# Three stages in one program: the last 15 of G's products inside attention's prologue, the MLP's first pair under attention's last batch

**Profiler page.** The page is one execution under the profiler, slowest core; times in us unless marked ns, Lnnn a source line. Parts: engine busy times, 40 slices in busy tenths (PEclk is TensorE's granted clock), DMA queues, the critical chain, the costliest instruction groups (busy, mean ns, idle before and its releaser), DMA issues. The chain is left out here.

```text
span 1387.5 us, 33319 instructions
## 1 busy us (share of the span) xinstructions
PE 1263.5 (91%) x11703; PEld 716.5 (52%) x11703; DVE 1032.2 (74%) x2358; ACT 888.2 (64%) x1761; POOL 299.5 (22%) x342
## 2 busy tenths in 40 slices
PE   7799757999999999999999998559999999999997
PEld 3688424555555555555555554324444444444443
DVE  4578447988999999999899897336676667666672
ACT  4567226877877878778778777435555555655652
POOL 1357311211121122112112210001212121212111
PEclk9999858999999999999999999859999999999999
DMA  7521021232232332322322312211111211121111
GB/s 173 132 60 48 25 69 46 74 113 81 88 110 66 103 99 69 111 93 74 111 84 83 112 63 79 67 37 43 43 43 43 84 42 42 42 75 50 42 43 35
DMA packets 71153, 100.43 MB, mean 72 GB/s; under 512 B 20272, under 2 KB 49104, under 8 KB 70992
## 3 DMA queue, kind: packets, MB, share of 16 engines
q1 hardware_dynamic: 70976, 97.57, 22.7%
q10 hardware_dynamic: 112, 1.99, 0.6%
HBM read 57.06 MB, written 23.07 MB: 58 GB/s over the span
## 5 line engine op out<-in xcount | busy, mean ns | idle before, releaser
L938 ACT ACTIVATE pt<-scores 128x1024 f32<-128x1024 f32 x256 | 263.1, 1030 | 143.3 <-PE scores L1378 141.8
L1553 ACT ACTIVATE g<-hidden,b1s 128x512 f32<-128x512 f32 x144 | 98.5, 686 | 131.2 <-PE hidden L1694 130.6
L1352 PE MATMUL ring<-wh,hha 128*128 128x432 f16 x384 | 136.9, 357 | 32.1 <-DVE hha L1129 30.8
L1694 PE MATMUL hidden<-hh,wh 128*128 128x512 f16 x432 | 152.0, 382 | 9.9 <-DVE hh L1634 9.2
L1641 DVE CAST gh<-g 128x512 f16<-128x512 f32 x144 | 71.4, 496 | 117.9 <-ACT g L1553 117.3
L1390 PE MATMUL heads_out<-pt,va 128*32 128x256 f32 x2048 | 138.5, 388 | 2.1 <-ACT OT L947 2.1
L1643 DVE TENSOR_TENSOR gl<-g,gh 128x512 f16<-128x512 f32 x144 | 115.3, 801 | 4.9
L1402 PE MATMUL ring<-oh,wh 128*128 128x256 f16 x384 | 107.5, 280 | 10.9 <-DVE ol L1235 10.9
L1694 PE MATMUL hidden<-hl,wh 128*128 128x512 f16 x288 | 110.2, 383 | 0.0
L1694 PE MATMUL hidden<-hh,wl 128*128 128x512 f16 x288 | 110.1, 382 | 0.0
L1705 PE MATMUL down<-gh,wh 128*128 128x512 f16 x288 | 109.3, 380 | 0.0
(11 more groups left out here) (256 smaller groups left out, 2922.1 us busy)
## 6 DMA issues: line engine op xcount, KB each, us to landing
recs<-recs_d SPq DMA_DIRECT2D x128, 128.0 KB, 2.7
xs<-x_in SPq DMA_DIRECT2D x32, 384.0 KB, 3.3
x1k<-x SPq DMA_DIRECT2D x32, 384.0 KB, 2.9
x_d<-x2s SPq DMA_DIRECT2D x32, 384.0 KB, 2.4
xp<-x_d SPq DMA_DIRECT2D x16, 768.0 KB, 4.7
y_out<-ys SPq DMA_DIRECT2D x32, 256.0 KB, 2.7
Gb<-G SPq DMA_DIRECT2D x64, 96.0 KB, 3.1
space<-weights_in SPq DMA_DIRECT2D x20, 276.0 KB, 2.8
```

The source lines that it names most:

```text
L938: nc.scalar.activation(pt[hp % 4][:].rearrange("p e k t -> p (e k t)"), SP[hp % 2][:].rearrange("p e n -> p (e n)"), ACT.Exp).then_inc(p_s ...
L1352: mm = nc.tensor.matmul(o[:, 0:432], x[p][:, k, 128 * t:128 * t + 128], w[:, k, c], start=(n == 0), stop=(n == 6))
L1553: nc.scalar.activation(g[j % 3][:], H1[j % 3][:], ACT.Gelu_apprx_tanh, bias=b1[:, j:j + 1], scale=1.0 / WS).then_inc(g_sb, 1)
L1694: mm = nc.tensor.matmul(H1[j % 3][:], w[:, k, c], x[:, k], start=(n == 0), stop=(n == 6))
```

**Old kernel.**

| | before |
|---|---|
| median of 3 runs | 1383.04 us |
| the profiled execution | 1389.27 us, span 1387.5 us |
| PE busy | 1263.5 us, 91% |
| VectorE busy | 1032.2 us, 74% |
| ScalarE busy | 888.2 us, 64% |
| GpSimd busy | 299.5 us, 22% |
| mean granted TensorE clock | 0.966 |
| slices 5 and 6 of 40 (139 to 208 us), PE busy in tenths | 5, 7 |
| slices 26 and 27 of 40 (867 to 937 us), PE busy in tenths | 5, 5 |

**Task.**

```python
U, _ = jnp.linalg.qr(P)                          # 288x64
R = expm(skew(silu(c) @ W.T + b))                # 32 matrices of 64x64
z = x @ U;  x = x + (z @ R - z) @ U.T            # layer 0
mod = silu(c) @ ada_w.T + ada_b                  # shift, scale, gate for both halves, gates through tanh
h = modulate(rmsnorm(x, g1), scale_msa, shift_msa)
q, k, v = split(h @ qkv_w.T + qkv_b)             # 16 heads of 18
o = softmax(norm(q) @ norm(k).T * 18**-0.5) @ v
x = x + gate_msa * (o @ proj_w.T + proj_b)
h2 = modulate(rmsnorm(x, g2), scale_mlp, shift_mlp)
x = x + gate_mlp * (gelu(h2 @ fc1_w.T + fc1_b) @ fc2_w.T + fc2_b)
```

**Change tried.** The three functions no longer open blocks. They return one function for each engine, and `build` puts those together in one block. Semaphores live to the end of the program; PSUM is one set of six banks (two pairs for scores, `heads_out`, three of `ring`) that all stages share, and `pt`, attention's store of exponentials, also holds `BD` and `UT` of the preparation and `gl`, `xp1` and `xf1` of the MLP.

At the first seam, product 0 and then 1 to 3 come ahead of attention's first slot, and 4 to 15 at fixed places in it; the clearing of `stk`, `va` and `id16` and the loads of `bq`, `qg` and `kg` move into `prepare`:

```diff
 # tensor
+            basis(0)                                   # end of prepare
+            for q in range(1, 4):
+                basis(q)
+            pe.wait_ge(ready, 2)
+            slots(pe, B, 3, 1, body, end=1)
                 from_basis(batch(2), centre)
+                if fixed(centre, -2):
+                    for q in range(8, 12):
+                        basis(q)
                 square_sum(batch(2), centre)
+                if fixed(centre, -2):
+                    for q in range(12, 16):
+                        basis(q)
                 to_basis(batch(3), centre)
+                if fixed(centre, -3):
+                    for q in range(4, 8):
+                        basis(q)
 # vector: basis(1), (3), (5), (7) ahead of the slots, then
                 add_x(batch(2), 1)
+                if fixed(centre, -2):
+                    for q in range(9, 16, 2):
+                        basis(q)
 # scalar: basis(0), (2) ahead; (4), (6) after z_out of sequence 0; (8), (10) after squares(0, part 0)
                 squares(batch(1), 1)
+                if fixed(centre, -1):
+                    basis(12)
+                    basis(14)
 # sync
+            sp.wait_ge(ready, 2)
                 sp.dma_start(xs[p][:], io["x"][s]...).then_inc(x_in[p], 16)
+                if fixed(m, 0):
+                    sp.wait_ge(g_act, 1)
                 for d in range(2):
                     sp.dma_start(Gb[p][D * d:D * d + D], ...).then_inc(x_in[p], 16)
```

At the second seam, the pair 0 of the MLP is normalised in attention's last slots (`head`), and the projection of sequence 31 moves into the MLP's first slot (`last`):

```diff
 # tensor, slot 31 of attention
                 values(batch(0), 1)
+                if fixed(centre, B - 1):
+                    pe.wait_ge(tr_sb, at((None, B - 1), 4, 2))
+                    head()                             # square_sum of pair 0
 # tensor, slot 0 of the MLP
                     up(mid, 7)
+                    if fixed(centre, 0):
+                        last()                         # project(31, 0..2)
                     down(mid, 2)
 # scalar, its slot 32 of attention
+                if fixed(centre, B):
+                    head(0)                            # squares of pair 0
                 exponential(batch(-1), 2)
                 ...
                 exponential(batch(-1), 5)
+                if fixed(centre, B):
+                    head(1)                            # Ln and Exp of pair 0
                 ...
                 squares(batch(2), 0)
+                if fixed(centre, B):
+                    head(2)                            # high(pair 0, 0..5)
 # scalar, slot 0 of the MLP: hidden(mid, 5), then normalised_high(31)
 # vector, slot 31 of attention
                 normalised(batch(-1))
+                if fixed(centre, B - 1):
+                    head(0)                            # mean_square of pair 0
                 ...
                 normalised_low(batch(-1))
+                if fixed(centre, B - 1):
+                    head(1)                            # newton_step, 6 scaled, 6 low of pair 0
                 ...
                 x2_tile(batch(-1), 0)
                 ...
                 reciprocals(batch(0))
 # vector, slot 0 of the MLP
                         halves(mid, j)
+                        if fixed(centre, 0) and j >= 4:
+                            last(j - 4)                # normalised, normalised_low, x2_tile of sequence 31
```

More of the change, by code:

```diff
@@ L150, in prepare @@
         ws = sb("ws", [128, 1])
-        ps = [ctx.enter_context(nc.psum_tensor(f"prep{i}", [128, 512], F32)) for i in range(8)]
-        XW, GA, MISC, EP = ps[0], ps[1:3], ps[3], ps[4:8]
+        EP = [keep["scores"][i // 2][:, i % 2] for i in range(4)]
+        XW, GA, MISC = keep["heads_out"], keep["ring"][0:2], keep["ring"][2]
         p_in, pt_in, c_in, bias_in, ada_in, small_in, a_in = [
@@ L271, in _ @@
                 nc.gpsimd.tensor_copy(BD[hi, CH * c:CH * c + CH, hi], Ac[hi, CH * c:CH * c + CH]).then_inc(bd_pool, 1)
+            pool.wait_ge(bd_pool, CH)
+            pool.wait_ge(setup_dve, 3)
+            nc.gpsimd.tensor_copy(stk[:, 0, H:2 * H, 3 * HD], gk[:, 2:3].broadcast_to([128, H]))
+            nc.gpsimd.tensor_copy(stk[:, 1, H:2 * H, 3 * HD], gk[:, 2:3].broadcast_to([128, H])).then_inc(setup_pool, 1)
+            pool.wait_ge(setup_pool, 3)
+            for t in range(2):
+                ins = nc.gpsimd.tensor_tensor(stk[:, t, H:2 * H, 3 * HD + 1], gk[:, 2:3].broadcast_to([128, H]),
+                                              stk[:, t, H:2 * H, 3 * HD], ALU.subtract)
+            ins.then_inc(setup_pool, 1)
+            pool.wait_ge(setup_pool, 4)
             for n in range(UNITS):
@@ L366, in _, with basis, on_vector @@
                                  GA[0][:, None, 0:REST].broadcast_to([128, R // REST, REST]), ACT.Copy).then_inc(inv_act, 1)
-            for q in range(0, 16, 2):
+            def basis(q):
                 act.wait_ge(g_mm, q + 1)
                 nc.scalar.activation(keep["G"][:, q], EP[q % 4][:, 0:W], ACT.Copy).then_inc(g_act, 1)
-        @block.vector
-        def _(dve):
+            return basis
+        def on_vector(dve):
             dc = Count(dve_step)
@@ L478, in _ @@
                     step(s)
+                if 0 <= s - SETUP < 5:
+                    setup(s - SETUP)
             hi = slice(0, D)
@@ L660, in _ @@
             pe.wait_ge(et_sb, CH)
[L661 to L664, removed]
+            basis(0)
+            return basis
+        return {"sync": on_sync, "gpsimd": on_gpsimd, "scalar": on_scalar, "vector": on_vector, "tensor": on_tensor}
 def at(m, per, k=0):
@@ L686, in uses, with fixed, slots @@
     return per * (c // 2) + k if i is None else i * per + (per * (c // 2) + k)
+def fixed(m, c):
+    return m is not None and m[0] is None and m[1] == c
 def valid(m, last):
     return None if m[0] is None and not 0 <= m[1] < last else m
-def slots(eng, last, ahead, behind, body):
+def slots(eng, last, ahead, behind, body, begin=0, end=0):
     first, final = (behind + 3) // 2, (last - 2 - ahead) // 2
@@ L701, in one @@
         body(lambda d: valid((i, c + d), last), (i, c))
-    for c in range(-ahead, 2 * first):
+    for c in range(begin - ahead, 2 * first):
         one(None, c)
@@ L707, in slots, with attention @@
         one(i, 1)
-    for c in range(2 * final + 2, last + behind):
+    for c in range(2 * final + 2, last + behind - end):
         one(None, c)
-def attention(nc, io, dram, keep):
+def attention(nc, io, dram, keep, sems):
     with ExitStack() as ctx:
@@ L723, in attention @@
         zT = sb("zT", [128, TH])
-        x1 = [sb(f"x1{p}", [R, KT, T]) for p in range(2)]
-        x1k = [sb(f"x1k{p}", [R, KT, T]) for p in range(2)]
-        x2s = keep["x2s"]
         sq = sb("sq", [R, KT, T])
[L728 to L734, removed]
+        sqa, ms, ln, ry, ru, rv, rs = [sb(n, [R, T]) for n in ("sqa", "ms", "ln", "ry", "ru", "rv", "rs")]
         h = sb("h", [R, KT, T])
@@ L914, in body, with on_scalar @@
                 add_squares(batch(1), 0)
[L916 to L928, removed]
+            pool.wait_ge(ready, 2)
             slots(pool, B, 1, 1, body)
-        @block.scalar
-        def _(act):
+        def on_scalar(act, basis, head):
             def exponential(m, hp):
@@ L1246, in x2_tile, with body @@
                                                ALU.mult, ALU.add).then_inc(x2_sb, 1)
-            def body(batch, _centre):
+            def body(batch, centre):
                 copy_turned(batch(0), 1)
@@ L1289, in body, with last, on_tensor @@
                 copy_turned(batch(1), 0)
-            dve.wait_ge(setup_pool, 3)
-            slots(dve, B, 2, 1, body)
-        @block.tensor
-        def _(pe):
+            basis(1)
+            basis(3)
+            dve.wait_ge(ready, 2)
+            basis(5)
+            basis(7)
+            slots(dve, B, 2, 1, body, end=1)
+            def last(n):
+                m = (None, B - 1)
+                if n == 0:
+                    normalised(m)
+                elif n == 1:
+                    normalised_low(m)
+                else:
+                    for k in range(KT):
+                        x2_tile(m, k)
+            return last
+        def on_tensor(pe, basis, head):
             AHEAD = 3
@@ L1373, in scores @@
                     pe.wait_ge(tr_sb, at(m, 4, 2 + hp // 2))
+                if fixed(m, 0) and hp == 0:
+                    pe.wait_ge(g_act, NP // 2)
+                    pe.wait_ge(g_dve, NP // 2)
                 wait(pe, p_sb, at(m, 8, hp - 1))
@@ L1429, in body, with last @@
                 values(batch(0), 3)
+                if fixed(centre, B - 1):
+                    pe.wait_ge(keep["ms_sb"], 1)
                 project(batch(-1), 2, centre)
                 qkv(batch(2), 0, 0, centre)
-            pe.wait_ge(setup_pool, 3)
-            slots(pe, B, 3, 1, body)
+            for q in range(1, 4):
+                basis(q)
+            pe.wait_ge(ready, 2)
+            slots(pe, B, 3, 1, body, end=1)
+            def last():
+                for k in range(KT):
```

(155 more changed lines are left out.)

203 lines of the change are left out of this document (105 added, 98 removed).

**Outcome.**

| | before | after |
|---|---|---|
| median | 1382.92 us (4 runs) | 1342.43 us (4 runs, 1341.12 to 1343.83) |
| the profiled execution | 1389.27 us, span 1387.5 us | 1341.12 us, span 1339.3 us |
| PE busy | 1263.5 us, 91% | 1250.6 us, 93% |
| VectorE busy | 1032.2 us | 1031.9 us |
| mean granted TensorE clock | 0.966 | 0.982 |

The account below looks back on a forecast made before the run. The prediction took TensorE as the limit in the bulk of both pipelines, with every engine waiting at the two seams. From 1383 us it took 29 for the second seam and 9 for the first: 1345 us, range 1334 to 1358.

Parts of the forecast that it names:

- the second seam: Hand-over from attention's end (projection of sequence 30) to the MLP's first matmul: 35.2 us pause, forecast to save 29 us.
- The first seam: Hand-over from the preparation's 16 products to attention's sequence 0: forecast to save 9 us.
- 4 that TensorE still waits: Attention to MLP: pair 0's last normalisation steps trail behind ScalarE's last heads, leaving TensorE about 4 us of waiting.
- 4 of projection that stay: Attention to MLP: the last projection's three tiles stay, now inside the MLP, for about 4 us.
- 2 of clock: Attention to MLP: TensorE without the long pause should give about 2 us more, from a clock of 0.57.
- what the interleaved products give back at the first seam: Start of attention: four products ahead of sequence 0's second matmul and four ahead of its mean square cost 6 us.
- 1 to 2 us of clock: Start of attention: products in the idle time may lift the clock from 0.50, for 1 or 2 us.
- the bias load: Preparation: this load might delay the weights, making the time come out higher; no size given.
- The rival way to a slower kernel: Pair 0's work holds up the last batch and projection, products delay the prologue: about 1388 us; slower given 0.04.

**Why the prediction was right, and which terms were mis-sized.**

The forecast was 1345 us (1334 to 1358) and the time is 1342.43. The two seams were named rightly and the direction was right. Added up, 38 us were forecast and 40.5 measured. Part of the closeness is luck. In the second seam, forecast at 29 us and measured at 28, 2 us less of waiting were offset by 1 us less of clock and about 1 us lost in the last batch. The first seam gave 2 to 4 us more than its 9, and the preparation, put at nothing, 1 to 3 us.

**The main cause.** TensorE no longer stands still where one stage hands over to the next. Between the end of sequence 30's projection and the MLP's first matmul the pause fell from 35.2 us to 2.1 us, and from product 0 to the first scores the time fell from 62.4 us to 49.5. The second seam is the larger part. Take the stretch from the loads that bring sequence 30's reciprocals back from DRAM, near the end of attention, to the end of the program. Before takes 510.6 and 509.8 us for it in its two profiles. The changed kernel takes 481.85, and so does the kernel in which only the products at the first seam are moved back: 28 us. TensorE's busy time in this stretch fell by 5 of them (473.1 to 467.9 us), as the same matmuls ran at the higher clock for longer; the rest is idle time.

**What the 28 us of the second seam consist of.** Undoing them in turn gives, for this stretch to the end: 481.85 us as changed; 493.75 with the projection of sequence 31 put ahead of the MLP (1357.39 us in all, the median of two runs near 1353.6 and two near 1361); 502.00 with pair 0's normalisation put behind that too (1365.36 us); 507.81 with ScalarE also held until sequence 31 is finished (1370.62 us, on a chip where before takes 1387.24); 510 before. So the projection under pair 0's matmuls brings 11.9 us, pair 0's early normalisation 8.3, squares and sums that need not wait for the other engines 5.8, and the block boundary itself some 2. Each of these is the difference of single profiles and sure to 1 or 2 us: the last batch, which comes ahead of the pause, took 14.5 and 15.8 us in two kernels with the same code up to there. The shares also depend on the order in which the moves are undone.

The prediction had 29 us here, as a pause of 35.2 us less 4 that TensorE still waits, less 4 of projection that stay, plus 2 of clock. The waiting was 2.1 us, since ScalarE's halves of pair 0 in float16 finished only 1.4 us behind TensorE's projection of sequence 30, and VectorE's last one 0.6 us later. The projection took 4.1 us, from 893.20 to 897.3, as forecast. Of the 2 us of clock about 1 came: the MLP's first matmuls still start 0.43 us apart from 877.38 to 880.4 and 0.22 after, where before they did so for 5.5 us and in its second profile for 5.0. And 0.7 to 1.5 us that the sum did not have were lost in the last batch, as the paragraph on the rival says.

**A step that the prediction did not see.** It laid the second seam's gain wholly to moved work. A kernel that keeps the order of the work there and only joins the blocks already has a pause of 28.3 us in place of 35.2 and 34.8, and 8 us less from the last loads of reciprocals to the end: each engine runs its own list ahead as far as its semaphores let it.

**The term that was mis-sized: what the interleaved products give back at the first seam.** The prediction put sequence 0's first matmul 13.5 us earlier and took back 6 us, because four products stand ahead of its second matmul and four ahead of its mean square, then added 1 to 2 us of clock. It makes 9 us. Measured, the first matmul comes 5.1 us behind product 0 where it was 20.0, so 14.9 us earlier. The delays exist: first matmul to first qkv product is 17.5 us, before 13.9. But by the first scores 1.6 us of that are back, and the whole loss, clock included, is 2.0 us (3.2 to 3.5 in three other kernels with the same seam), where the forecast had 6 less 1 to 2. The net is 13.0 us in these profiles, 11 to 11.5 in the three others. The clock did rise, from a granted mean of 0.67 over this stretch to 0.75 or 0.76; what that alone is worth was not measured. With all 16 products put ahead of attention again the stretch takes 54.2 us and the kernel 1345.58 us: of the 11 to 13 us, 8 come from the early setup and the missing boundary and 3 to 5 from the interleaving.

**The preparation.** No gain was forecast, and a loss was feared from the bias load. Product 0 starts between 151.6 and 155.0 us in five profiles with one block, and at 155.5 and 158.1 in the two of before. From the 23rd step of the factorisation on (the one that updates 42 columns), these five take 96.5 to 97.9 us to product 0 and the two 100.0 and 100.1. In the five the matmuls' pace nearly doubles sooner, at 75 to 82 us, in the two at 83.5 and 86. That the change causes this was not tried, and its cause is open; it is 1 to 3 us of the 40.

**The rival way to a slower kernel** (fixed orders on VectorE and ScalarE hold up the last batch and its projection by all that is saved) came about only as a small loss. From the loads of sequence 30's reciprocals to the end of its projection it takes 17.3 and 17.2 us with all moves at the second seam in place, 16.5 in the kernel with the last projection put ahead of the MLP, and 15.8 in both profiles of before. Pair 0's work pushes the x2 tiles (attention's results) of sequence 30 and the reciprocals of sequence 31 back on VectorE, to 877.98 us, yet the projection's operand is ready at most 0.3 us before TensorE comes to it. That margin is thin.

**What to carry to other kernels.**

Where the profile by slices shows every engine low at a hand-over of stages, look for the chain that each side runs alone (a DMA round trip, a normalisation) and put the other side's matmuls over it; count what each move brings by itself, since here TensorE's wait of 10.9 us for the softmax sums and pair 0's normalisation of 15.6 us gave 11.9 and 8.3. Join the blocks first: it moved no work and gave 6 to 8 of the second seam's 28 us, as squares and sums then ran under the wait of another engine. Work put into an idle prologue in fixed program order costs less than its length, but not nothing: 12 products of 0.7 us put behind sequence 0's first matmul, instead of ahead of it, let that matmul start 8 us sooner and cost 3 to 5 us of this on the way to the first scores.

**What the runs showed of the hardware.**

- In the preparation the same eight matmuls take 2.08 us up to some moment and 1.16 us after it. The moment lies at 75 to 82 us in the five profiles with one block, and at 83.5 and 86 in the two of before. In the first profile of before the granted clock is given as 1.00 for 60 to 82 us as for 84 to 100 (first fence: busy time by stretch; second: TensorE's timeline). The durations look like the 1.2 GHz level before that moment and 2.4 GHz after. The Trainium skill, "TensorE: Matmul & The Clock Gate", section "Seeing it yourself", warns that the recorded clock events are not always reliable; this trace bears that out, if the durations are what they seem. TensorE was busy for 22.00 us of the first stretch and 15.83 of the 16 of the second.

```profile
60.00:82.00 22.00, 22.00 (x131) 20.05 (x129) 12.02 (x45) 10.14 (x30) 12.07 (x12) 1.00 0.24 66
84.00:100.00 16.00, 15.83 (x160) 14.06 (x158) 14.93 (x60) 12.46 (x39) 9.64 (x14) 1.00 0.20 55
```

```profile
79.36 2.08 PE L568 MATMUL prep<-XY,BD 128*128 128x128 f32 x8
82.16 1.77 PE L568 MATMUL prep<-XY,BD 128*128 128x128 f32 x8
84.33 1.16 PE L568 MATMUL prep<-XY,BD 128*128 128x128 f32 x8
```

- The write of 16 KB of reciprocals to DRAM landed 2.5 us after its issue in the median. In some slots it took 3.7 to 4.5 us: in four of the 32 in the first profile of before, in two in its second, in one or none in the five with one block. The kernel waits for this round trip once a sequence. Three slots with two such writes took 65.9 us where they took 61.3 without, and over the whole middle of the program such a write went with 1 to 2 us. The Trainium skill, "DMA: Bandwidth & Descriptors", section "Latency and other measured facts", says that access to HBM takes longer under load; in the two slow slots near the end of attention the kernel issued the same writes and loads in its second profile, where they took 2.5 and 2.9 us, so load alone is not shown to be the cause.
- The start of the preparation's product 0 moved by 6.5 us over seven profiles (151.61 to 158.12), which is larger than some of the effects studied here. The last third of the program repeats better: 481.85 us in both kernels with the whole change at the second seam, 510.6 and 509.8 in the two profiles of before. The middle does not, with 654.0 to 656.2 us in five profiles.
